# Attention scores in two products per head instead of three: 64 contraction rows with the low part stacked by DMA

**Profile.** How to read it: one execution, slowest core, us unless ns; L and a number is a source line. 1 busy time by engine, 2 the same in 40 slices (tenths; PEclk the granted TensorE clock), 3 DMA queues, 4 the chain that set the end, 5 groups by cost and what they waited for, 6 DMA issues and landing times. The chain is left out here.

```text
span 2518.3 us, 40451 instructions
## 1 busy us (share of the span) xinstructions
PE 2097.8 (83%) x12352; PEld 1549.3 (62%) x12352; DVE 1599.7 (64%) x3423; ACT 1223.7 (49%) x1756; POOL 1072.1 (43%) x1237
## 2 busy tenths in 40 slices
PE   5887788785299999997689999999999959999950
PEld 5776677675288888886344444444444438888840
DVE  5665656563266666664467777777777746766747
ACT  3333343331166666664355555556555516776730
POOL 2235433343133333333624455435544235777750
PEclk9998898897599999998799999999999979999985
DMA  6343232401455555543321112111131005555549
GB/s 255 127 144 138 88 136 110 151 28 45 154 179 179 178 176 180 179 154 100 119 67 68 69 57 90 67 51 53 63 110 34 4 27 177 189 173 179 187 129 354
DMA packets 161725, 312.86 MB, mean 124 GB/s; under 512 B 37565, under 2 KB 101282, under 8 KB 157569
## 3 DMA queue, kind: packets, MB, share of 16 engines
q1 hardware_dynamic: 129408, 269.73, 32.2%
q0 software_dynamic: 32256, 42.40, 5.0%
HBM read 205.65 MB, written 152.64 MB: 142 GB/s over the span
## 5 line engine op out<-in xcount | busy, mean ns | idle before, releaser
L1565 ACT ACTIVATE c_att<-c_att 128x1024 f32<-128x1024 f32 x256 | 270.7, 1058 | 284.2 <-DVE c_att L1756 281.7
L1756 DVE TENSOR_TENSOR c_att<-c_p_s,adj 128x1024 f32<-128x1024 f32 x256 | 300.0, 1212 | 89.6 <-PE c_p_o L1308 83.9
L869 POOL DMA_INDIRECT moe_y<-b_y,b_goal x160 | 170.8, 1068 | 365.0 <-DVE b_y L951 326.2
L1999 POOL DMA_INDIRECT moe_y<-d_y,d_goal x256 | 256.5, 1002 | 115.4 <-issue 51.2
L1295 PEld LDWEIGHTS c_p_s<-c_xcth,c_xpth 32*128 32x128 f32 x512 | 48.2, 185 | 244.1 <-DVE c_att L1756 125.8
L117 PE MATMUL b_p_y<-b_w2h,b_hh 128*128 128x256 f32 x640 | 186.8, 292 | 6.8 <-DVE b_hl L123 6.5
L1295 PE MATMUL c_p_s<-c_xcth,c_xpth 32*128 32x512 f32 x512 | 129.9, 505 | 63.0 <-DVE c_att L1756 61.6
L118 PE MATMUL b_p_y<-b_w2l,b_hh 128*128 128x256 f32 x640 | 178.8, 279 | 0.0
L119 PE MATMUL b_p_y<-b_w2h,b_hl 128*128 128x256 f32 x640 | 178.6, 279 | 0.0
L123 DVE TENSOR_TENSOR b_hl<-b_ht,b_hh 128x512 fp32r<-128x512 f32 x160 | 110.8, 693 | 103.5 <-ACT b_ht L1065 103.5
L333 POOL DMA_INDIRECT moe_in<-a_xn,a_rows x128 | 134.5, 1051 | 57.6 <-issue 30.7
(11 more groups left out here) (235 smaller groups left out, 6060.1 us busy)
## 6 DMA issues: line engine op xcount, KB each, us to landing
b_w<-in_moe_w SPq DMA_DIRECT2D x80, 512.0 KB, 5.9
moe_in<-a_zeros SPq DMA_DIRECT2D x65, 520.0 KB, 11.6
d_xin<-moe_in SPq DMA_DIRECT2D x64, 520.0 KB, 3.6
adj<-in_adj SPq DMA_DIRECT2D x32, 1024.0 KB, 6.3
b_xin<-moe_in SPq DMA_DIRECT2D x40, 520.0 KB, 5.9
c_g<-moe_y SPq DMA_DIRECT2D x32, 512.0 KB, 4.4
moe_y<-c_zeros SPq DMA_DIRECT2D x32, 512.0 KB, 6.9
d_w<-in_moe_w SPq DMA_DIRECT2D x64, 256.0 KB
```

Source lines behind the costliest of these rows:

```text
L869: pool.indirect_dma_start(out=m["moe0_y"], out_offset=bass.IndirectOffsetOnAxis(ap=goal[:, h, t:t + 1], axis=0), in_=y[:, h, t, :], in_off ...
L1565: act.activation(part, part, ACT.Tanh).then_inc(att_ready, 1)
L1756: dve.tensor_tensor(att[:, u % 2, 2 * c:2 * c + 2, :], p_s[:, 2 * c:2 * c + 2, :], adj[:, h, u % T, :].unsqueeze(1).broadcast_to([P, 2, N] ...
L1999: pool.indirect_dma_start(out=m["moe1_y"], out_offset=bass.IndirectOffsetOnAxis(ap=goal[:, h, t:t + 1], axis=0), in_=y[:, h, t, :], in_off ...
```

**Old kernel.**

| what | value |
|---|---|
| time, median of 3 runs | 2522.26 us (2518.63 to 2530.02) |
| profiled execution: its own time | 2520.14 us |
| profiled execution: span of the trace | 2518.3 us |
| PE busy (TensorE matmuls) | 2097.8 us, 83% |
| PEld busy (weight loads, overlapping PE) | 1549.3 us, 62% |
| DVE busy (VectorE) | 1599.7 us, 64% |
| ACT busy (ScalarE) | 1223.7 us, 49% |
| POOL busy (GpSimd) | 1072.1 us, 43% |
| first and last scores matmul of the attention | 1225.9 us, 2019.8 us |

**Reference program.**

```python
def _L1_gnn_ref(X, A, Wp, bp, C):                 # 16 graphs, 512 nodes, 8 heads of 32
    Xp = jnp.einsum('bnd,hdk->bhnk', X, Wp) + bp[None, :, None, :]
    Xc = jnp.einsum('bhnk,hjk->bhnj', Xp, C)
    attn = jnp.tanh(A[:, None] * jnp.einsum('bhnj,bhmj->bhnm', Xc, Xp))
    Xh = jnp.einsum('bhnm,bhmk->bhnk', attn, Xp)
    out = jnp.moveaxis(Xh, 1, 2).reshape(X.shape[0], X.shape[1], -1)
    return jax.nn.relu(out)
...
x = x + _L0_gnn_ref(_layernorm(x, axis=-1), adj, ...)
x = x + _L0_ffn_ref(_layernorm(x, axis=-1), ...)       # 8 experts, best two
x = x + _L1_gnn_ref(_layernorm(x, axis=-1), adj, ...)  # the attention, float32
x = x + _L1_ffn_ref(_layernorm(x, axis=-1), ...)       # 64 experts, best two, and a shared one
return x
```

**Change tried.** The score of a head becomes two products instead of three. The high and the low part of xp are stacked on 64 partitions of xpth (the neighbouring head's 32 rows in a second slot of the tile), and the high part of xc stands twice on the same 64 partitions of xcth: one product over 64 rows replaces high by high and low by high. The third product, high by low, stays one over 32 rows. The two heads of a half are now c and c + 2 of the group (`head_of`), so that their 64-row products use rows 0 to 63 and 64 to 127.

ScalarE writes each high part into both slots of its tile (1,024 elements per partition instead of 512). `pack` on SyncE's queue then overwrites one block of each with 16 DMA transfers per graph, each of 32 partitions by 512 float32 (64 KB) within the chip's memory: four of the low part of xp, after `xct_done`, and four of the high part of xc, after `xct_lo`, for each of the two groups. TensorE waits for these transfers (`s_pack`) ahead of the first scores of each group. The pack of graph b + 1 stands in the queue behind that graph's adjacency and ahead of the next `load_g`. The semaphores gate_ready and cd_split are merged into x2_step and init.

```diff
@@ -1101,8 +1101,8 @@
         xpf = sb(ctx, "c_xpf", [P, GRP, N])
-        xpth, xptl = sb(ctx, "c_xpth", [P, 3, N], F32R), sb(ctx, "c_xptl", [P, 3, N], F32R)
-        xcth, xctl = sb(ctx, "c_xcth", [P, GRP, N], F32R), sb(ctx, "c_xctl", [P, GRP, N], F32R)
+        xpth, xptl = sb(ctx, "c_xpth", [P, 3, 2, N], F32R), sb(ctx, "c_xptl", [P, GRP, N], F32R)
+        xcth, xctl = sb(ctx, "c_xcth", [P, GRP, 2, N], F32R), sb(ctx, "c_xctl", [P, GRP, N], F32R)
         att = sb(ctx, "c_att", [P, 2, HG, N])
@@ -1129,15 +1129,17 @@
         of = lambda f, par: 0 if f == 0 else 1 + par
+        head_of = lambda i: i // 2 + 2 * (i % 2)
+        twice = lambda i: p_w[:, i, :].unsqueeze(1).broadcast_to([P, 2, N])
         s_w, s_in, init = sem("w"), [sem("in0"), sem("in1")], sem("init")
-        gate_ready, x2_step, s_g = sem("gate_ready"), sem("x2_step"), sem("g")
+        x2_step, s_g = sem("x2_step"), sem("g")
         ln1_step, ln1_rs, xn_ready = sem("ln1_step"), sem("ln1_rs"), sem("xn_ready")
...
         xpt_done, xpt_ready, xpt_lo = sem("xpt_done"), sem("xpt_ready"), sem("xpt_lo")
-        cd_split = sem("cd_split")
+        s_pack = [sem("pack0"), sem("pack1")]
         xct_done, xct_hi, xct_lo = sem("xct_done"), sem("xct_hi"), sem("xct_lo")
@@ -1150,6 +1152,7 @@
         R1, R2 = 6, 11
+        ADD = 2 + 2 * T
@@ -1165,6 +1168,20 @@
                 sp.dma_start(adj[:, par], a["adj"][b]).then_inc(s_in[par], 16)
+            def pack(b, par):
+                for f in range(GRP):
+                    sp.wait_ge(xct_done, GRP * b + f + 1)
+                    for i in range(HG):
+                        r, to = DH * i, DH * (i + 1 - 2 * (i % 2))
+                        sp.dma_start(xpth[to:to + DH, of(f, par), i % 2, :].bitcast(F32), xptl[r:r + DH, f, :].bitcast(F32))\
+                          .then_inc(s_pack[f], 16)
+                    sp.wait_ge(xct_lo, GRP * b + f + 1)
+                    for i in range(HG):
+                        r, to = DH * i, DH * (i + 1 - 2 * (i % 2))
+                        sp.dma_start(xcth[to:to + DH, f, i % 2, :].bitcast(F32), xcth[r:r + DH, f, i % 2, :].bitcast(F32))\
+                          .then_inc(s_pack[f], 16)
@@ -1177,13 +1194,14 @@
             load_adj(0, 0)
-            sp.wait_ge(x2_step, 2 * T)
+            sp.wait_ge(x2_step, ADD)
             load_g(1)
+            pack(0, 0)
...
                 if not (isinstance(b, int) and b + 2 >= B):
-                    sp.wait_ge(x2_step, 2 * T * (b + 2))
+                    sp.wait_ge(x2_step, ADD * (b + 2))
                     load_g(b + 2)
@@ -1192,6 +1210,7 @@
                     load_adj(b + 1, 1 - h)
+                    pack(b + 1, 1 - h)
             pairs(sp, B, graph)
@@ -1205,23 +1224,23 @@
                 if not is_at(b, 0):
-                    pool.wait_ge(x2_step, 2 * T * b)
-                pool.tensor_copy(ggate[:], m["gate0"][:, bass.ds(b * 2 * T, 2 * T)]).then_inc(gate_ready, 1)
+                    pool.wait_ge(x2_step, ADD * b)
+                pool.tensor_copy(ggate[:], m["gate0"][:, bass.ds(b * 2 * T, 2 * T)]).then_inc(x2_step, 1)
                 pool.wait_ge(s_g, 32 * (b + 1))
                 own_wait(pool, mark_pool)
-                pool.wait_ge(gate_ready, 2 * b + 1)
+                pool.wait_ge(x2_step, ADD * b + 1)
                 own_wait(pool, mark_pool)
...
                                                  None, ALU.mult)
-                ins.then_inc(gate_ready, 1)
-                pool.wait_ge(gate_ready, 2 * b + 2)
+                ins.then_inc(x2_step, 1)
+                pool.wait_ge(x2_step, ADD * b + 2)
                 own_wait(pool, mark_pool)
...
                         if k == 1:
-                            pool.wait_ge(x2_step, 2 * T * b + t + 1)
+                            pool.wait_ge(x2_step, ADD * b + t + 3)
                             own_wait(pool, mark_pool)
@@ -1289,10 +1308,14 @@
                 s, tok = of(f, par), slice(t * P, (t + 1) * P)
-                for n, (left, right) in enumerate(((xpth, xcth), (xpth, xctl), (xptl, xcth))):
-                    for i in (2 * c, 2 * c + 1):
-                        r = slice(DH * i, DH * i + DH)
-                        mm = pe.matmul(p_s[:, i, :], left[r, s, tok], right[r, f, :], start=(n == 0), stop=(n == 2))
+                if t == 0 and c == 0:
+                    pe.wait_ge(s_pack[f], 16 * 2 * HG * (b + 1))
+                for i in (2 * c, 2 * c + 1):
+                    r = slice(2 * DH * (i % 2), 2 * DH * (i % 2) + 2 * DH)
+                    pe.matmul(p_s[:, i, :], xpth[r, s, c, tok], xcth[r, f, c, :], start=True, stop=False)
+                for i in (2 * c, 2 * c + 1):
+                    r = slice(DH * head_of(i), DH * head_of(i) + DH)
+                    mm = pe.matmul(p_s[:, i, :], xpth[r, s, c, tok], xctl[r, f, :], start=False, stop=True)
                 mm.then_inc(s_done, 1)
@@ -1304,8 +1327,9 @@
                 for i in range(HG):
-                    col = DH * (HG * f + i)
-                    mm = pe.matmul(p_o[DH * i:DH * i + DH, :], xp[:, par, t, col:col + DH], att[:, u % 2, i, :],
+                    r = DH * head_of(i)
+                    col = P * f + r
+                    mm = pe.matmul(p_o[r:r + DH, :], xp[:, par, t, col:col + DH], att[:, u % 2, i, :],
                                    start=(t == 0), stop=(t == T - 1))
@@ -1330,7 +1354,7 @@
                 s = of(f, par)
-                exact(pe, p_w[:, bank, :], (cdh[:, f, :], cdl[:, f, :]), (xpth[:, s, :], xptl[:, s, :]), True, True)\
+                exact(pe, p_w[:, bank, :], (cdh[:, f, :], cdl[:, f, :]), (xpth[:, s, 0, :], xptl[:, f, :]), True, True)\
                     .then_inc(xct_done, 1)
@@ -1471,8 +1495,6 @@
                         if u + 1 < UNITS:
-                            if u + 1 == T and c == 0:
-                                pe.wait_ge(xct_lo, GRP * b + 2)
                             scores(b, h, u + 1, c)
@@ -1486,8 +1508,7 @@
             pe.wait_ge(s_w, 16 * NL)
-            pe.wait_ge(init, 4)
-            pe.wait_ge(cd_split, 2)
+            pe.wait_ge(init, 6)
             project_first()
@@ -1525,7 +1546,7 @@
             act.wait_ge(init, 4)
-            act.activation(cdh[:], cd[:], ACT.Copy).then_inc(cd_split, 1)
+            act.activation(cdh[:], cd[:], ACT.Copy).then_inc(init, 1)
@@ -1533,7 +1554,7 @@
                 act.wait_ge(xpt_done, GRP * b + f + 1)
-                act.activation(xpth[:, of(f, par), :], p_w[:, bank, :], ACT.Identity, bias=bpc[:, f:f + 1])
+                act.activation(xpth[:, of(f, par)], twice(bank), ACT.Identity, bias=bpc[:, f:f + 1])
                 act.activation(xpf[:, f, :], p_w[:, bank, :], ACT.Identity, bias=bpc[:, f:f + 1])\
@@ -1543,7 +1564,7 @@
                 act.wait_ge(xct_done, GRP * b + f + 1)
-                act.activation(xcth[:, f, :], p_w[:, bank, :], ACT.Copy).then_inc(xct_hi, 1)
+                act.activation(xcth[:, f], twice(bank), ACT.Copy).then_inc(xct_hi, 1)
@@ -1628,11 +1649,11 @@
             dve.wait_ge(s_w, 16 * NL)
-            dve.wait_ge(cd_split, 1)
-            low_part(dve, cdl[:], cd[:], cdh[:]).then_inc(cd_split, 1)
+            dve.wait_ge(init, 5)
+            low_part(dve, cdl[:], cd[:], cdh[:]).then_inc(init, 1)
             def stats1(b):
-                dve.wait_ge(x2_step, 2 * T * (b + 1))
+                dve.wait_ge(x2_step, ADD * (b + 1))
                 norm_stats(dve, x, b, st1, mv1, ln1_step, 2 * b, mark_dve)
@@ -1655,11 +1676,11 @@
                 s = of(f, par)
-                low_part(dve, xptl[:, s, :], xpf[:, f, :], xpth[:, s, :]).then_inc(xpt_lo, 1)
+                low_part(dve, xptl[:, f, :], xpf[:, f, :], xpth[:, s, 0, :]).then_inc(xpt_lo, 1)
...
                 dve.wait_ge(xct_hi, GRP * b + f + 1)
-                low_part(dve, xctl[:, f, :], p_w[:, bank, :], xcth[:, f, :]).then_inc(xct_lo, 1)
+                low_part(dve, xctl[:, f, :], p_w[:, bank, :], xcth[:, f, 0, :]).then_inc(xct_lo, 1)
```

**Forecast.** TensorE was tightest (46.12 of 50 us busy), alternating with VectorE. Of 31 to 59 us saved, 15 to 39 arrive; with 5 us for first transfers, 10 to 34 us less, likeliest 22: 2500 us, range 2474 to 2527.

**Outcome.** New time over old: 1.0094, so slower.

The changed kernel takes 2546.31 us (median of 10 runs, 2531.66 to 2552.69) against 2519.68 us before (10 runs): a ratio of 1.0094, 95% interval 1.0074 to 1.0114. It is slower by about 1%. The profiled execution took 2550.9 us, with a span of 2549.0 us.

What follows compares the result with a forecast made beforehand.

Steps and rivals of the forecast that it cites:

- The saved matmuls: TensorE's scores in steady attention: one pair of matmuls fewer, 0.12 to 0.23 us per half, 31 to 59 us over 256 halves.
- a step from 64-row to 32-row matmuls: Inside each half's scores on TensorE: a change of form seems to cost about 0.11 us.
- The prediction's way to the other side: Each half's 64/32-row switch drains, say 0.35 us; half loses 0.12 us, about 2542 us; slower by over 0.5%: chance 0.15.
- half to two thirds: Share of TensorE's saving in steady attention counted as reaching the kernel's time: 15 to 39 us.
- a faster TensorE would wait longer for VectorE's products: Steady attention: where VectorE sets the pace, TensorE's saving only becomes waiting, so not all of 31 to 59 us arrives.
- The first graph: Start of the attention: nothing hides the first transfers, estimated to cost 5 us.
- The transfers of the later graphs: Graphs after the first: transfers issued about two units ahead of the scores that need them; no cost counted.
- The double-width writes: ScalarE in steady attention: they fall into its 23 us of idle time per 50 us window; no cost counted.

**Why the prediction was wrong.**

The prediction said 22 us faster; the kernel became 26.6 us slower. The main cause is the clock that TensorE is granted: in the steady attention its mean falls from 0.98 to 0.93. In 13 graphs of it TensorE stands at half clock for 102 us instead of 31 us, and they take 694.3 us instead of 666.2 us. Two smaller terms go with it: the shorter scores bring only 0.2 to 0.7 us per graph, and the first graph's transfers cost 8 us.

**The saved matmuls: the term was mis-sized.** The prediction counted 0.12 to 0.23 us less per half, 31 to 59 us over 256 halves, taking a step from 64-row to 32-row matmuls at about 0.11 us. A half went from 0.91 us to 0.86 us only, 13 us in all; most halves took 0.89 us before, which leaves 8 us. With the third product over 64 rows too, so that the step is gone, a half took 0.66 us: the step costs 0.20 us. It shows in the rows as 0.43 us from a pair to the next instruction, where a pair followed by its own form takes 0.23 to 0.33 us. The Trainium skill's page "TensorEngine Tiling (Array Packing)", section "Key Properties", says that "Changing tiling mode (not just tile) drains the TensorE"; the runs agree in that the change of mode costs time, here 0.20 us. The prediction's way to the other side, a drain of 0.35 us that leaves a half slower, had the mechanism right and the size wrong: at 0.20 us a half still gains. That its 2542 us come near the measured 2546.31 us is luck: the loss came by the clock and not by slower halves. How much of the gain arrives where the clock holds is not settled: with the transfers taken out, graphs without a fall of the clock took 49.5 to 50.0 us against 50.2 to 50.5 us before, 0.2 to 0.7 us less, where 16 halves save 0.5 to 0.8 us. The prediction let half to two thirds arrive.

**The clock was not in the sum at all: the step that failed.** The prediction added times at full clock. It even said that a faster TensorE would wait longer for VectorE's products, but priced that only as gain that does not arrive. Taking a pair of matmuls out leaves TensorE less to do between the waits for VectorE: at one place of each graph it waited 1.21 us before, 1.28 us with two products and no transfers, and 1.36 us in the changed kernel. The clock fell there in none of 13 graphs, in 3 of 12, and in 8 of 9 (of those whose clock had not fallen just before). Five facts bear out that the clock is what costs the time:

- With the 64-row product issued twice, 59 us of work more, the clock rose to 0.99 and the time by 5 us only; 13 graphs became 8.8 us shorter in the trace. The wait named above fell to 0.9 us, and the clock held there in all 13 graphs. If the work had been the cost, it would have been the other way round.
- With the step between the forms gone, the kernel was 30 us faster than the changed one, but its clock stayed at 0.93: the step and the clock are two separate losses.
- Within one trace of the changed kernel, a graph at a mean clock of 0.97 took 51.0 us and one at 0.88 took 56.2 us, with the same 229 matmuls.
- Runs of one and the same program, the changed kernel, go from 2531.66 us at a mean clock of 0.918 to 2552.69 us at 0.907, 1.8 us for each 0.001. Its mean clock is 0.009 lower than that of the kernel before, which is 16 of the 23 us between the means of their runs.
- Compared at an equal clock, the changed kernel is only 6.5 us slower than the one before. The first graph's 8 us less the 3 us that the shorter scores bring by the same fits (2529.5 us without transfers against 2532.7 us) come near to that.

On this the Trainium skill's page "TensorE: Matmul & The Clock Gate", section "Part 1: The HAM clock gate", says that "the default state is throttled, and activity releases the throttle". The run with the product issued twice agrees: more activity, clock 0.93 to 0.99.

**The first graph: right in kind, 8 us instead of 5.** The prediction said that nothing hides the first transfers. TensorE waits 5.16 us for them and then starts at half clock, and the first graph takes 39.3 us instead of 31.4 us. Without the first graph's transfers it took 31.1 us; with these transfers alone the kernel was 7 us slower than with none.

**The transfers of the later graphs: right that they land in time, wrong that they cost nothing.** The prediction had them issued about two units ahead of the scores that need them, and put them at nothing. No wait is ended by a transfer after the first graph, and with three 32-row products they cost the steady graphs 2 us in the trace (668.6 against 666.2 us). But with the two products of the change they cost 8 us: without them the same matmuls had a clock of 0.97 in the traced run, with them 0.93. Over all runs and the whole span the mean clock was 0.920 before, 0.918 with three 32-row products and the transfers, 0.916 with two products and no transfers, and 0.911 with two products and the transfers: each alone lowers it a little, and both together lower it most. A way from the transfers to the clock shows in the traces: TensorE's wait for transfers that had long landed stands behind its wait for VectorE's product, and at that place it started the scores 1.33 us after the product's start instead of 1.25 us. That is the difference between the 1.36 us and the 1.28 us named above. The runs took out this wait and the transfers together, so that it is the whole cause is argued and not shown; why the clock falls in one graph and not in another at a wait of the same length stays open.

**The double-width writes cost nothing that shows.** The prediction let them fall into ScalarE's idle time. ScalarE's busy time rose by 24 us, from 1223.7 to 1247.9 us, in a time in which it mostly waits for VectorE; that part of the prediction held, as far as the run with three 32-row products and all else of the change bears it out: beyond the first graph it lost 2 us. No run takes the double writes out beside two products, so a share of theirs in the fall of the clock is not excluded.

**What to carry to other kernels.**

Where a matrix engine alternates with waits for another engine, look at the granted clock of the stretch before pricing a change there: matmuls taken out may come back as time at half clock, and an equal number of busy microseconds with fewer instructions in a window is the sign of it. Keep a group of small matmuls in one form of rows: here one change of form inside the group, 0.20 us, took nearly all that a removed pair of matmuls gave. Where runs of one program scatter, set their times against their clocks, and compare two kernels at an equal clock as well as by medians. And look at what stands behind a wait that an engine really sits in: a second wait there, for something long done, still put off the next matmul by 0.08 us here.

**What was not expected of the hardware.**

- Adding 59 us of matmuls raised the granted clock from 0.93 to 0.99 and cost 5 us.
- Of two waits of nearly the same length at the same place of a graph, 1.96 us and 2.02 us, one left the clock at full speed and the other was followed by half clock.
- A wait for transfers that had landed some 6 us before, placed behind the wait for VectorE's product, put off TensorE's start by 0.08 us (1.33 instead of 1.25 us after the product's start).
- A step from 64-row to 32-row matmuls and on cost 0.20 us per group, though either form alone runs two heads side by side at 0.23 to 0.33 us per pair.
